# Spreading expert weights over the partitions: DMA from a DRAM scratch in place of matmuls with 0/1 matrices

**Profiler page.** One profiled execution on the slowest core, in us unless ns is written; L12 is line 12 of the kernel. 1 busy time (PEld: TensorE's weight loads), 2 busy tenths in 40 slices (PEclk: granted clock), 3 DMA queues, 4 the chain that ended last, 5 costly groups with the idle time before them and its releaser, 6 DMA issues.

```text
span 711.3 us, 13172 instructions
## 1 busy us (share of the span) xinstructions
PE 635.2 (89%) x2872; PEld 488.5 (69%) x2872; DVE 548.4 (77%) x1128; ACT 439.2 (62%) x839; POOL 411.1 (58%) x410
## 2 busy tenths in 40 slices
PE   0288999899998999889998999979998999998996
PEld 0266787677865778667876678657785678766775
DVE  5878868688677878799686986877777796897763
ACT  1767456674667638584576855666474945776544
POOL 7456554664647566466455746475564575556473
PEclk9999999999999999999999999989999999998999
DMA  5300100001000010000000000000000000000000
GB/s 198 104 0 2 31 1 2 16 0 29 0 1 15 0 29 0 16 0 10 21 0 16 0 29 0 1 15 0 29 0 16 15 0 0 0 30 0 2 1 15
DMA packets 14671, 11.56 MB, mean 16 GB/s; under 512 B 992, under 2 KB 13472, under 8 KB 14624
## 3 DMA queue, kind: packets, MB, share of 16 engines
q1 hardware_dynamic: 13968, 10.88, 4.8%
q10 hardware_dynamic: 656, 0.24, 0.1%
HBM read 9.02 MB, written 2.10 MB: 16 GB/s over the span
## 4 chain that ended last, share of the span: by engine, by line
PE 72%; issue 9%; POOL 9%; DVE 6%; ACT 2%; DMA 0%; POOLq 0%; DVEq 0%; ACTq 0%; PEldq 0%
PE bank L1004 17%; PE bank L1005 15%; PE bank L1006 15%; PE bank L1143 7%; PE bank L1107 4%; POOL spread_hi L493 4%; POOL spread_lo L493 3%; PE bank L1111 2%; PE bank L1116 2%; PE bank L1091 2%; PE bank L1075 2%; POOL pl L361 1%; PE bank L1083 1%; DVE prod L940 1%; DVE pl L361 1%
## 5 line engine op out<-in xcount | busy, mean ns | idle before, releaser
L940 DVE TENSOR_TENSOR prod<-hid,bank 128x512 f32<-128x512 f32 x256 | 173.9, 680 | 80.3 <-ACT hid L675 54.8
L361 POOL TENSOR_TENSOR pl<-prod,ph 128x512 fp32r<-128x512 f32 x112 | 151.6, 1360 | 91.9 <-ACT ph L684 81.5
L675 ACT ACTIVATE hid<-bank 128x512 f32<-128x512 f32 x256 | 151.6, 596 | 40.3 <-PE bank L1006 39.0
L684 ACT ACTIVATE ph<-prod 128x512 fp32r<-128x512 f32 x224 | 140.2, 629 | 58.0 <-DVE prod L940 41.8
L361 DVE TENSOR_TENSOR pl<-prod,ph 128x512 fp32r<-128x512 f32 (+1 forms) x152 | 123.9, 819 | 2.9 <-ACT ph L684 1.8
L1143 PE MATMUL bank<-CW,stair 128*128 (+1 forms) x256 | 103.2, 408 | 16.9 <-DVE prod L940 16.6
L1004 PE MATMUL bank<-pl,dn_hi 128*128 128x512 f32 (+1 forms) x264 | 108.4, 410 | 10.1 <-DVE pl L361 5.5
L1004 PE MATMUL bank<-XL,up_hi 128*128 (+2 forms) x264 | 116.1, 440 | 0.1
L1005 PE MATMUL bank<-XH,up_lo 128*128 (+2 forms) x264 | 106.6, 404 | 0.0
L1006 PE MATMUL bank<-XH,up_hi 128*128 (+2 forms) x264 | 106.2, 402 | 0.0
L1005 PE MATMUL bank<-ph,dn_lo 128*128 128x512 f32 (+1 forms) x264 | 104.6, 396 | 0.0
(11 more groups left out here) (149 smaller groups left out, 1012.2 us busy)
## 6 DMA issues: line engine op xcount, KB each, us to landing
x_tok<-x SPq DMA_DIRECT2D x8, 256.0 KB, 2.9
x_res<-x SPq DMA_DIRECT2D x8, 256.0 KB, 3.0
out<-S SPq DMA_DIRECT2D x8, 256.0 KB, 2.7
decay<-w_up SPq DMA_DIRECT2D x2, 512.0 KB, 7.2
decay<-w_down SPq DMA_DIRECT2D x2, 512.0 KB, 4.9
xc<-w_up SPq DMA_DIRECT2D x1, 512.0 KB, 8.5
hid<-w_up SPq DMA_DIRECT2D x1, 512.0 KB, 9.3
prod<-w_down SPq DMA_DIRECT2D x1, 512.0 KB, 9.8
```

What stands on the lines that cost most here:

```text
L361: eng.tensor_tensor(pl[0:n, p % DEPTH, :], prod[0:n, p % DEPTH, :], ph[0:n, p % DEPTH, :].bitcast(F32), ALU.subtract).then_inc(low_ready[l ...
L675: act.activation(hid[:, p % HIDS, :], bank[U_BANK[p % len(U_BANK)]][:, :], ACT.Silu).then_inc(u_read.sem, 1)
L684: act.activation(ph[0:n, p % DEPTH, :], prod[0:n, p % DEPTH, :], ACT.Copy).then_inc(high_ready["act"].sem, 1)
L940: dve.tensor_tensor(prod[:, p % DEPTH, :], hid[:, p % HIDS, :], bank[C_BANK[p % len(C_BANK)]][:, :], ALU.mult)\
```

**Old kernel.**

| Quantity | Before |
|---|---|
| three executions, us | 711.93, 711.10, 711.81 |
| span of the profiled execution, us (no other time of it is recorded) | 711.3 |
| TensorE busy (matmul) | 635.2 us, 89% |
| TensorE weight loads, which overlap | 488.5 us, 69% |
| VectorE busy | 548.4 us, 77% |
| ScalarE busy | 439.2 us, 62% |
| GpSimd busy | 411.1 us, 58% |
| moved by DMA | 11.56 MB, mean 16 GB/s |
| chain that ended last, by engine | TensorE 72%, issue 9%, GpSimd 9%, VectorE 6%, ScalarE 2% |
| the `weights` matmuls (L1143) in that chain | 7% |

**Reference program.**

```python
def _L0_ffn_ref(x, centroids, expert_biases, Ws_up, Ws_down, W_up, W_down):
    shared = jax.nn.silu(xf @ Ws_up) @ Ws_down
    aff = xf @ centroids.T
    biased = aff + expert_biases
    _, idx = jax.lax.top_k(biased, TOP_K)
    sel = jnp.take_along_axis(aff, idx, axis=1)
    w = jax.nn.sigmoid(sel)
    w = w / (jnp.sum(w, axis=-1, keepdims=True) + 1e-08)
    cw = jnp.zeros((T, E)).at[jnp.arange(T)[:, None], idx].add(w)
    h = jax.nn.silu(jnp.einsum('td,edf->etf', xf, W_up))
    y = jnp.einsum('etf,efd->etd', h, W_down)
    routed = jnp.einsum('etd,te->td', y, cw)
    return (shared + routed).reshape(B, S, D)
...
xn = _layernorm(x)
s = _L0_attn_ref(xn, ...)      # in-projection, causal conv, chunked state scan, gated norm, out-projection
x = x + s * _silu(_L0_ffn_ref(xn, ...))
```

**Patch.**

- The routing weights are no longer split in a high and a low part. After two transposes rather than four per element they lie in `cws`, with the token chunk and the expert over the partitions, as float32.
- SyncE stores `cws` in a DRAM scratch `cw_rows` (two alternate halves of 64 x 512), and then loads it back in 16 blocks per element, each of two pairs (four experts); a block's DMA reads the rows with a partition step of zero, so that each row lands on 64 partitions. Blocks lie in a ring `cwb` of four, 128 x 2 x 512 each.
- `weigh` reads `cwb` in SBUF rather than a PSUM bank. The `weights` matmuls, `stair`, its making at the start, `CW` and `cw_cat` are gone.
- Experts are paired as (p, p + 32), not (2p, 2p + 1); the host's layout of `w_up` and `w_down` follows.
- The free PSUM banks go to `up` (three, from two) and to the common ring (four, from three). `sz` has two halves.
- The slots of the next element's projections and router are one to four earlier. SyncE's stream is unrolled over the elements, with the load of the residual, the store of the result and the load of the next input placed between the blocks.

```diff
@@ -22,11 +22,13 @@
 
 LN_ODD = (11, 9, 7, 5, 3, 1)
 
-RING = 3
+RING = 4
 
 DEPTH = 4
 
 HIDS = 3
+
+BLOCKS = 4
 
 
 class Signal:
@@ -59,7 +61,7 @@
 
 
 
-def build(nc, x, w_proj, w_out_t, conv_w, rows, w_up, w_down, ws_up, ws_down, out):
+def build(nc, x, w_proj, w_out_t, conv_w, rows, w_up, w_down, ws_up, ws_down, cw_rows, out):
     NB, T, D = x.shape
     J = T // P
     E = rows.shape[1] - 8
@@ -100,11 +102,11 @@
         upper = sb("upper", [P, P])
         ones = sb("ones", [P, P])
         later = sb("later", [P, P], F32R)
-        stair = sb("stair", [P, E, F], F32R)
         minus_half = sb("minus_half", [P, J])
 
         XH, XL = sb("XH", [P, 2, T], F32R), sb("XL", [P, 2, T], F32R)
-        CW = sb("CW", [P, 2, T], F32R)
+        cws = sb("cws", [P, J // 2, P])
+        cwb = sb("cwb", [P, BLOCKS, 2, T])
...
         rstd = sb("rstd", [P, J])
         xh, xl = sb("xh", [P, T], F32R), sb("xl", [P, T], F32R)
-        sz = sb("sz", [P, J, DI])
+        sz = sb("sz", [P, 2, J, DI])
         btd = sb("btd", [P, J, BTD])
         xraw = sb("xraw", [P, G, T + K - 1])
...
         sig = sb("sig", [P, J, E])
         wsum, wrec = sb("wsum", [P, J]), sb("wrec", [P, J])
-        cw_cat = sb("cw_cat", [P, J, 2, E])
         smask = sb("smask", [P, 2, P])
         mix = sb("mix", [P, 2, H, P])
...
@@ -147,9 +148,7 @@
         x_res = sb("x_res", [P, J, D])
 
         bank = [ctx.enter_context(nc.psum_tensor(f"bank{i}", [P, 512], F32)) for i in range(8)]
-        U_BANK, C_BANK, Y_BANK = (3, 4), (5, 6), 7
-
-        C_LEAD = 2
+        U_BANK, RING_BANK, Y_BANK = (3, 4, 5), (0, 1, 2, 6), 7
 
 
 
@@ -173,15 +172,15 @@
 
         SLOT = {"conv": [1, 1], "bc": [2], "cum": [2], "between": [2, 3, 4, 4], "xct": [7, 10, 14, 19],
                 "score": [7, 10, 14, 19], "y": [12, 15, 19, 22], "delta": [12, 15, 19], "ygt": [17, 19, 22, 25],
-                "outp": [19, 22, 24, 30], "xnt": [15], "tok": [20, 21, 21, 23], "cwt": [33]}
+                "outp": [19, 22, 24, 30], "xnt": [15], "tok": [19, 20, 20, 21], "cwt": [29]}
 
 
         DOWN_SLOT = [2, 3, 4, 4, 5, 6, 8, 9, 11, 12, 12, 13, 15, 16, 16, 18, 19, 20, 20, 20, 24, 24, 24, 25, 26,
                      27, 30, 31, 31, 32, 33, 35, 35]
 
         WHEN = {"taps": [2, 3, 4, 4, 3, 5], "xc": [5, 7], "spread": [0, 1, 3, 4], "decay": [6], "stats": [12],
-                "xn": [15], "xl": [16], "keep": [21], "dt": [24], "dt_exp": [25], "dt_rest": [32], "route": [24, 25],
-                "sigmoid": [24, 26, 27, 28, 29, 29, 30, 30]}
+                "xn": [15], "xl": [16], "keep": [21], "dt": [22], "dt_exp": [23], "dt_rest": [31], "route": [22, 23],
+                "sigmoid": [23, 24, 25, 26, 27, 27, 28]}
 
         def slot_of(fill):
...
         def bank_of(name, k=0):
-            return bank[place[name, k] % RING]
+            return bank[RING_BANK[place[name, k] % RING]]
 
         def wait_bank(pe, b, name, k=0, alone=False):
...
         NQ = NP + 1
         u_filled, u_read = signal("up_in_psum", NQ), signal("hidden_ready", NQ)
-        c_filled = signal("weights_in_psum", NP)
         prod_ready = signal("weighted_hidden_ready", NP)
 
...
             return tile[:, bass.ds(b % 2, 1), :].rearrange("p a t -> p (a t)")
+
+        def half(tile, b):
+
+            return tile[:, bass.ds(b % 2, 1), :, :].rearrange("p a j d -> p (a j) d")
 
         def apart(eng):
 
...
@@ -417,13 +420,50 @@
 
             def finish(b):
 
-                fin_step.wait_previous(sp, b)
-                sp.dma_start(x_res[:, :, :], dram_at(x_view, b)).then_inc(xres_landed, 16)
                 fin_step.wait(sp, b)
                 sp.dma_start(dram_at(out_view, b), S[:, :].rearrange("p (j d) -> p j d", j=J)).then_inc(stored, 16)
                 sp.wait_ge(stored, b * 16 + 16)
                 sp.sem_inc(fin_read.sem, 1)
 
+            def load_residual(b):
+
+                sp.dma_start(x_res[:, :, :], dram_at(x_view, b)).then_inc(xres_landed, 16)
+
+            def store_weights(b):
+
+                cw_kept.wait(sp, b)
+                kept = cw_rows[bass.ds(b % 2, 1), :, :].rearrange("a e (k j t) -> (a j) e k t", k=J // 2, j=2)
+                for j in range(2):
+                    sp.dma_start(kept[j], cws[j * E:(j + 1) * E, :, :]).then_inc(cw_stored.sem, 16)
+                cw_stored.wait(sp, b)
+
+            def spread_weights(b, blocks):
+
+                for i in blocks:
+                    if i >= BLOCKS:
+                        prod_ready.wait(sp, b, 2 * (i - BLOCKS) + 1)
+                    else:
+                        prod_ready.wait_previous(sp, b, 2 * (i - BLOCKS) + 1 + NP)
+                    kept = cw_rows[bass.ds(b % 2, 1), :, :].rearrange("a (h q) t -> (a h) q t", h=2)
+                    pairs = kept[:, 2 * i:2 * i + 2, :].rearrange("h q t -> h (q t)")
+                    sp.dma_start(cwb[:, i % BLOCKS, :, :].rearrange("p q t -> p (q t)"),
+                                 pairs.unsqueeze(0).to_broadcast([F, 2, 2 * T])).then_inc(cwb_landed[i % BLOCKS], 16)
+
+            def window(b, done, following, loading):
+
+                spread_weights(b, range(BLOCKS, BLOCKS + 2))
+                if done is not None:
+                    finish(done)
+                load_residual(b)
+                spread_weights(b, range(BLOCKS + 2, 11))
+                if loading is not None:
+                    load(loading)
+                spread_weights(b, range(11, NP // 2))
+                if following is not None:
+                    store_weights(following)
+                    spread_weights(following, range(BLOCKS))
+
+            cw_stored.start(sp)
             load(0)
             sp.dma_start(land_proj, w_proj).then_inc(w_proj_landed, 16)
             for n, (src, hi, lo) in enumerate(SPLITS):
@@ -432,10 +472,10 @@
                     sp.wait_ge(s_split_lo, n - LANDS + 1 + 3)
                 sp.dma_start(land[n % LANDS], src).then_inc(s_piece[n % LANDS], 16)
             load(1)
-            with sp.Fori(0, NB - 2) as b:
-                load(b + 2)
-                finish(b)
-            finish(NB - 2)
+            store_weights(0)
+            spread_weights(0, range(BLOCKS))
+            for b in range(NB):
+                window(b, b - 1 if b else None, b + 1 if b + 1 < NB else None, b + 2 if b + 2 < NB else None)
             finish(NB - 1)
...
@@ -455,15 +495,6 @@
             pool.affine_select(out=upper[:, :], in_=upper[:, :], compare_op=ALU.is_ge, fill=0.0, base=0,
                                pattern=[[1, P]], channel_multiplier=-1).then_inc(s_const, 1)
 
-
-            pool.memset(stair[:, :, :].rearrange("p e f -> p (e f)").bitcast(F32), 0.0).then_inc(s_stair, 1)
-
-            def make_stair(n):
-                pool.wait_ge(s_stair, n + 1)
-                pool.affine_select(out=stair[:, :, :], in_=stair[:, :, :].bitcast(F32), compare_op=ALU.not_equal,
-                                   fill=1.0, base=-n * E, pattern=[[-1, E], [0, F]], channel_multiplier=1)\
-                    .then_inc(s_stair, 1)
-
             def enter(b):
                 yield WHEN["stats"][0]
...
@@ -551,8 +582,6 @@
 
             mixer = Mixer(enter(0))
             mixer.advance(max(WHEN["stats"][0], WHEN["xn"][0]))
-            make_stair(0)
-            make_stair(1)
             mixer.advance(LAST)
             for n in POOL_SPLITS:
                 split_low(pool, n)
...
@@ -588,8 +617,9 @@
                     yield SLOT["tok"][j] + 1
                     filled["tok"].wait(act, b, j)
                     ps = bank_of("tok", j)
-                    yg_ready.wait_previous(act, b, j)
-                    act.activation(sz[:, j, :], ps[:, 0:DI], ACT.Silu).then_inc(sz_ready.sem, 1)
+                    if not first(b):
+                        yg_ready.wait_previous(act, b - 1, j)
+                    act.activation(half(sz, b)[:, j, :], ps[:, 0:DI], ACT.Silu).then_inc(sz_ready.sem, 1)
                     route_step.wait_previous(act, b)
                     filled["delta"].wait_previous(act, b)
                     act.activation(btd[:, j, :], ps[:, DI:TOK], ACT.Copy).then_inc(btd_ready.sem, 1)
@@ -602,9 +632,9 @@
                 act.activation(sig[:, :, :], btd[:, :, N + H:], ACT.Exp, scale=-1.0).then_inc(affexp_ready.sem, 1)
                 yield SLOT["cwt"][0] + 1
                 filled["cwt"].wait(act, b)
-                if not first(b):
-                    gate_ready.wait_previous(act, b - 1)
-                act.activation(at(CW, b), bank_of("cwt")[:, :], ACT.Copy).then_inc(cw_kept.sem, 1)
+                cw_stored.wait_previous(act, b)
+                act.activation(cws[:, :, :].rearrange("p k t -> p (k t)"), bank_of("cwt")[:, 0:J // 2 * P], ACT.Copy)\
+                    .then_inc(cw_kept.sem, 1)
 
...
@@ -837,14 +867,6 @@
                     route_step.wait(dve, b, J + 5)
                     dve.tensor_tensor(sig[:, :, :], sig[:, :, :], wrec[:, :].unsqueeze(2).to_broadcast([P, J, E]), ALU.mult)\
```

(56 more changed lines are left out.)

**Estimate beforehand.** The prediction took TensorE to set the pace: 711.8 us less 59 for the removed matmuls gives 653, the start about zero, plus 10 for VectorE's slower product, about 663 us. It predicted 662 us, range 638 to 692.

**Outcome.** Run time went up by 8.0%.

| | Before | After |
|---|---|---|
| median, us | 711.45 | 767.49 |
| executions, us | 709.86 to 711.93 | 765.42 to 770.73 |
| ratio after / before | | 1.080 (95% interval 1.076 to 1.083) |
| span profiled, us | 711.3 | 763.7 |
| TensorE busy / VectorE busy, us | 635.2 / 548.4 | 619.5 / 638.7 |

The median before has a fourth execution, of 709.86 us, beside the three named above. Now and then an execution is over 1.5% longer than the others of its kernel, and the ratios leave such executions out.

What follows compares the result with a forecast made beforehand.

Steps and rivals of the forecast that it cites:

- TensorE sets the pace: Steady part: TensorE is the limiting engine, busy 74.98 of 80 us at a granted clock of 0.98, against 62.14 for VectorE.
- the saving is 256 x 0.23 = 59 us: TensorE's chain: removing 256 matmuls of 0.23 us each saves 59 us, giving 653 us if the other gaps stay.
- at worst that is 36 us more VectorE time: Weighting product on VectorE: reading weights from SBUF takes 819 ns, not 680, so at worst 256 x 0.14 = 36 us.
- charged at 10 us: Added to the total for the product's extra VectorE time, as VectorE and TensorE then stand close and in lockstep.
- 2.32 us for the split of the weights: Start of the kernel: splitting the routing weights was said to leave the chain, taking 2.32 us with it.
- the loads are hidden: Steady part: one 512 KB load per 4.7 us takes 7.2 us; the ring of four leaves about 13 us.
- The strongest rival named: Loads: DMAs sustain only a block per 5.5 us, so about 746 us; ending slower was given 0.10 overall.
- the start nets to zero: Start: 4.35 and 2.32 us leave the chain; a store and first load, estimated 3 and 7 us, come in.

**Why the prediction was wrong.**

Main cause. The change made the kernel slower because its weighting product (silu's result times the routing weights, on VectorE) reads both inputs from SBUF. Such a VectorE `tensor_tensor` and a GpSimd instruction that reads SBUF shut each other out. In the changed kernel 167 of the 256 products began while a GpSimd instruction ran; 160 of them outlasted it, and the median one ended 549 ns after it, near the time that a product needs in all. The 89 that began with GpSimd idle took 672 to 694 ns. With only this operand moved from PSUM to SBUF in the kernel before, with all matmuls kept and no load added, the product's mean rose from 680 to 1016 ns and the kernel took 772.0 us against 713.3, 59 us more. In the changed kernel with three banks in its common ring of PSUM banks, not four, the same operand put back into a PSUM bank took the time from 792.9 to 712.7 us. The Trainium skill states this rule in "SBUF — State Buffer", section "Who interferes with whom": a DVE (VectorE) instruction with two SBUF inputs contends with a GpSimd instruction that reads SBUF, and one with at most one SBUF input, outside the two-port modes, doesn't. The traces agree: in every kernel run whose product has a PSUM input, none of its 256 instructions took over 694 ns, and those with two SBUF inputs took up to 2067 ns. GpSimd's `pl`, the low part of the product, went from a median of 1296 to 1704 ns.

Point by point:

- The prediction: TensorE sets the pace. Right for the kernel before: there a VectorE at 77% had room, and TensorE idled only 5 of 80 us. Wrong for the kernel after. 256 matmuls that nobody reads, added to the changed kernel with its common ring at three banks, left it at 792.8 us against 792.9.
- The prediction: the saving is 256 x 0.23 = 59 us if the other gaps stay. The gaps didn't stay. With nothing but the matmuls and the waits on them taken out of the kernel before it took 676.5 us, 35.5 us less. TensorE's busy time fell by 52 us, not 59; its idle time grew by 15 us, and VectorE reached 81% of the span. A freed turn is worth its length only as long as the same engine is waited for.
- The prediction: the product reads SBUF; at worst that is 36 us more VectorE time, off TensorE's queue, charged at 10 us. This is the step that failed, twice. Its size was wrong: it was taken from the 819 ns of VectorE's `pl`, another instruction with two SBUF inputs; the product added 359 ns in the mean, 92 us in all, and GpSimd's `pl` gained 23 us as well (112 x 0.206). And its place was wrong: it isn't off the path. The product stands between silu and both parts of it that the `down` matmuls need, so its hold-ups reach TensorE: the chain that ended last went from 72% TensorE to 30% VectorE, 25% issue and 23% TensorE. With only the operand moved, in the kernel before, this step cost 59 us where 10 were charged; in the changed kernel with three banks in the ring it cost 80 us. The trace of the kernel before had shown the signal. VectorE's `pl` took 819 ns in the mean, but 691 in the median and up to 1836. And the prediction itself read from the start of that trace that the normalization stood behind GpSimd's building of the 0/1 matrices; its other row there, 2.32 us for the split of the weights, looks the same. That instruction took 294 ns in the median:

```profile
L843 DVE CAST cw_cat<-sig x8: 293/294/2314, 36.0 to 621.0; 128x256 fp32r<-128x256 f32 x8
```

The slow one ended at 38.3 us, just after a GpSimd instruction that had run from 35.6 to 38.2 us.
- The prediction: the loads are hidden. Right, by the best test: with 66 MB of the loads taken out of the changed kernel it took 768.2 us against 767.5. The strongest rival named, a block per 5.5 us and 746 us in all, had the direction right for a wrong reason; a block (512 KB, four experts' rows) lands in 4.1 us, and the changed kernel's product waited for one once, 5.8 us at the start. The Trainium skill says in the same section of that page that a DMA never contends with a compute engine; the product stayed at 680 ns with the stream of loads added to the kernel before, which agrees. That kernel still took 721.2 us against 713.3, 8 us more, and where from is open. Where the router's slots were put back, as told below, an element's first block does come late, and the products wait 20 to 33 us for it in all.
- The prediction: the start nets to zero. Right within 2.7 us: the first product began at 40.8 us, before at 43.5. Its own terms give 3 us more, not zero: 6.7 us leave, and a store and a load come in, estimated at 3 and 7 us and measured at 2.2 and 4.4.
- Not in the prediction: TensorE's clock. At an element's end of the changed kernel TensorE worked 1.95 of 5 us and was then granted 0.50 of its clock for the next 5 us, and a matmul's turn there is 0.43 us in place of 0.23. The mean granted clock fell from 0.975 to 0.919. The Trainium skill gives start-to-start times of 426.7 and 215.7 ns for 512 columns at the two levels ("TensorE: Matmul & The Clock Gate", section "Wait — 56ns, not 53.3ns?"), and the trace agrees on the slower level; on the faster it has 0.23 us, a little more than the page, and the measured turn is the one used here. The clock is no rival for the main cause: the added matmuls that raised its mean from 0.893 to 0.938 left the time where it was, and the fastest kernel below (687.3 us) ran at a mean of 0.93, as did the kernel before with only the operand moved (772.0 us). What the lower clock costs by itself no run shows.

The path from 712 to 767 us, by runs that differ in the steps named. Matmuls out: 712.0 to 676.5. With the rest of the change (the loads, the moved slots, the third `up` bank, the unrolled SyncE stream) and the product on a fixed PSUM bank, the common ring at three: 712.7, of which 12.7 us went when the slots of the next element's projections and router were put back, and 8.9 more when the weights were transposed two slots earlier, so that the first block of an element came less late. The last 691.2 - 676.5 = 15 us are not resolved between the loads, a wait of 20 us for first blocks that was left, the third `up` bank and the unrolled stream. The second SBUF input: 712.7 to 792.9. A fourth bank in the common ring: 792.9 to 767.5.

The idea of the change could pay, and its second SBUF input is what stood in the way. With silu written into two PSUM banks of its own, so that the product reads one input from PSUM and the loaded weights from SBUF, the kernel took 703.3 us. With the slots of the router put back as well it took 696.7 us, and with the transposes of the weights two slots earlier than that 687.3 us, at a ratio of 0.964 (0.962 to 0.966) to the kernel before.

**What to carry to other kernels.**

Before an operand of VectorE moves from PSUM to SBUF, count the SBUF inputs of that instruction and the share of time in which GpSimd is busy. Look at minimum, median and maximum of a group like it, not only at its mean, and at whether the engine behind it waits. If bytes must lie in SBUF, give the other operand a PSUM bank of its own, released by the engine that fills the next step, not one that TensorE waits to refill. Work taken off the busiest engine is worth its full time only until the next engine is waited for: here 35.5 of 59 us.

**What the runs showed beyond what was expected.**

- GpSimd pays too: its `pl`, unchanged by the edit, rose from 1360 ns in the mean to 1557 ns when only VectorE's operand moved to SBUF.
- 256 more matmuls of 128x512, in the kernel with two SBUF inputs and three banks in the common ring, cost nothing (792.9 and 792.8 us) and raised the mean granted clock from 0.893 to 0.938.
- Silu written in place into the bank that TensorE refills gave back all that it gained: the product fell from 1039 to 681 ns and the kernel stayed at 766 us, with three such banks and with four. TensorE waited 82 and 74 us for the product there, 16 us for silu in the changed kernel.
- One bank more in the common ring of PSUM banks was worth 25 us to the kernel with two SBUF inputs (792.9 to 767.5 us). What it is worth with one SBUF input was not run.
